# Idle products on TensorE in a six-layer kernel: more of them in three places, and the score weights of odd and even heads in turn

## The chip, the cores and the metric

The kernel runs on the 8 cores of one Trainium2 chip. Each core works on one batch row of 512 positions by 128 features, with its own copy of all weights; nothing is exchanged between cores. Cores 0 to 3 are one die, cores 4 to 7 the other. The metric is the device time of one execution in microseconds (us), set by the slowest core. TensorE has two clock levels in the records: a granted clock of 1.00 is 2.4 GHz, 0.50 is 1.2 GHz.

## The reference

Six residual layers on `x` (8 x 512 x 128, fp32), each behind a layer norm without weights:

```
x = x + 0.5 * mlp(ln(x))              # relu(x W1 + b1) W2 + b2, 128 -> 512 -> 128
x = x + latent_attention(ln(x))       # 16 heads of 64; keys, values from a latent of 32; causal softmax
x = x + 0.5 * mlp(ln(x))
x = x + 0.5 * fp4_ffn(ln(x))          # silu(gate) * up, 128 -> 352 -> 128
x = x + decayed_attention(ln(x))      # 16 heads of 8; causal softmax times a decay matrix
x = x + 0.5 * fp4_ffn(ln(x))
```

`fp4_ffn` rounds the input of each of its linear layers, and each weight, to FP4 values in blocks of 16 along the summed axis: maximum of the block, divided by 6, scale, round to the grid, scale back. Scores, softmax and sums are fp32.

## The kernel before

The program is written out by hand for each engine; an instruction starts when those ahead of it on its engine are through and its semaphores have the counts it waits for. The 512 positions are four tiles of 128, and these are two halves (`HALVES`) of two tiles each. In the layer norm VectorE makes the moments, GpSimd the power -0.5, VectorE the normalised rows; TensorE transposes them and ScalarE copies them to `nT`. fp32 matmuls appear in the trace as two passes, each with its own weight load, so n products are 2n rows; fp32 transposes are one pass.

**First MLP and the entry of the latent attention.** TensorE ends `mlp_down` of the second half, makes the score weights (`score_weights`, L1522: for each of 16 heads a product of 64 rows; the 8 even heads lie in rows 0 to 63, the 8 odd ones in rows 64 to 127), transposes the two halves (`att_turn`, L247), and makes `first_rows` (L558), `latent_rows` (L546), `first_rows` again and two projections (L539). ScalarE copies each result (L723, L706, L690) and VectorE subtracts the copy (L847, L842, L831), behind a part of the FP4 weights' quantisation (`weights`, L1458 to L1464). The first scores (`natural(0)`, L468) wait for both first rows and the latent rows.

**Attention.** A group of four heads is ten units. `natural(n)` makes the scores of unit n in one of five banks, VectorE takes maxima, ScalarE the exponentials (L655), `turn_unit(m)` transposes them five steps later (L496), VectorE or ScalarE copies them, and `values` (L524) multiplies them with the values. In the decayed attention (layer 5) VectorE and GpSimd also multiply with the decay. `natural(5)` is the first that waits for exponentials, since it takes the bank of `natural(0)` again.

**FP4 layers** (the fourth and sixth, `gated`). VectorE is busy without a gap there: it quantises the rows, then for each half the products silu(gate) * up in `fp4_quantise` (L1063 to L1094), and TensorE transposes each rounded tile (`fp4_turn_product`, L1009), ScalarE copies it, and TensorE multiplies it with the down weights (`fp4_down`, L1019). Then comes the residual on VectorE (L1143) and, after the fourth layer, the norm of the decayed attention.

**Idle products.** `warm(pe, k, bank, times)` (L193) makes `times` products of the identity with itself into a bank that nobody reads then. The table `WARM` says how many stand in which place: `half` between the two halves' transpositions at the entry of the latent attention, `x`, `halves`, `product` and `second` in the FP4 layers (`second` ahead of the second half's `fp4_turn_product`), `norm` ahead of the decayed attention's transpositions, `relu` ahead of the second MLP, and `natural`, which no call uses before the change.

Of the kernel before, what the change touches and what calls it, by code (L numbers as in the profile page):

```python
# [22 lines left out]
H = 16  # L23
G = 4
NG = H // G
LD, HD = 32, 64
# [152 lines left out]
def wait(eng, sem, count):  # L179

    if count > 0:
# [2 lines left out]

WARM = dict(start=0, half=0, x=(12, 26), halves=(7, 7), product=(12, 12), second=6,
            norm=12, natural=1, relu=8, rows=(0, 0))


def warm(pe, k, bank, times):
    for _ in range(times):
        pe.matmul(k.bank[bank][:, 0:P], k.ident[:, :], k.ident[:, :], start=True, stop=True)  # L193
# [62 lines left out]
SCORE_BANKS = (6, 1)  # L256
# [58 lines left out]
PAIR_UNITS = UNITS // 2  # L315

TURNS = (5, 6)
VALUES = 7
# [15 lines left out]
def turn_at(n):  # L334

    m = n - TURN_LAG
    return m if 0 <= m < ALL_UNITS else None
# [9 lines left out]
def spread_at(g):  # L347
    return inverse_at(g) + 2
# [13 lines left out]
def project_at(n):  # L362

    g, u = divmod(n - 4, PAIR_UNITS + 1)
    return g + 2 if u == 0 and 0 <= g < NG - 2 else None
# [74 lines left out]
def att_tensor(pe, k, s, latent, output_weights=None):  # L440
# [87 lines left out]
    def spread(count):  # L528

        pe.wait_ge(s.rx, count)  # L530
        if latent:
            wait(pe, s.yn, count - 1)
        for i in range(T):
            last = pe.transpose(k.bank[spread_bank(latent)][:, i * P:(i + 1) * P],
                                k.rspread[:, i, :, :].rearrange("p h r -> p (h r)"), k.ident[:, :])
        last.then_inc(s.bc, 1)

    def project(g, bank):
        pe.matmul(k.bank[bank][:, :], k.wqk[:, g, :], k.nT[:, :],  # L539
                  start=True, stop=True).then_inc(s.q, 1)  # L540
# [8 lines left out]
    def all_values():  # L549
        out = k.bank[VALUE_ROWS_BANKS[latent]]  # L550
        w = LD if latent else D
        for t in range(T):
            last = pe.matmul(out[:, t * w:(t + 1) * w], k.nT[:, t * P:(t + 1) * P],
                             k.wkv[:, 0, :] if latent else k.wv5[:, :], start=True, stop=True)
        last.then_inc(s.vp, 1)
# [13 lines left out]
    else:  # L569
# [4 lines left out]
        all_values()  # L574
    warm(pe, k, 0, WARM["rows"][latent])
    for n in range(LAST_STEP):
        if n < ALL_UNITS:
            natural(n)
        if latent and n == 2:
            pe.wait_ge(s.ql, 1)  # L580
            output_weights()
        if latent and n == 3:
            all_values()
        g = project_at(n) if latent else None
        if g is not None:

            pe.wait_ge(s.ql, 1 if g == 2 else 3)
            if g == 2:
                pe.wait_ge(k.act_w, 1)
            project(g, VALUES)  # L590
        m = turn_at(n)
        if m is not None:
            turn_unit(m)
        for g in range(NG - 1):
            if latent and n == spread_at(g):
                if g == 0:
                    pe.wait_ge(s.ql, NG)
                spread(g + 1)
            for a in HALVES:
                if n == values_at(g) + a:  # L600
                    values(g, a)
        if latent and n == LAST_STEP - 4:
            att_output(pe, k, s, latent, 0, range(NG - 1))
        if not latent and n == LAST_STEP - 2:
            values(NG - 1, 0)
# [541 lines left out]
def build(nc, a):  # L1147
    ctx = ExitStack()
    with ctx:
        k = Buffers()  # L1150
# [91 lines left out]
        for q in k.hquant:  # L1242
# [6 lines left out]
        wqT, wkT = cut(H // 2, P), cut(H // 2, LD)  # L1249
# [13 lines left out]
        pe_w, act_w, dve_w, w_scaled, w4q, w4t = (  # L1263
            sem(n) for n in ("pe_w", "act_w", "dve_w", "w_scaled", "w4q", "w4t"))
# [249 lines left out]
        def _(pe):  # L1514
            pe.wait_ge(made, 1)
            warm(pe, k, 0, WARM["start"])

            def score_weights(odd):

                rows = slice(odd * HD, (odd + 1) * HD)  # L1520
                for n in range(H // 2):
                    last = pe.matmul(k.bank[SCORE_BANKS[odd]][:, n * LD:(n + 1) * LD],  # L1522
                                     wqT[rows, n, :], wkT[rows, n, :], start=True, stop=True)
                last.then_inc(pe_w, 1)

            for h in HALVES:
                mlp_turn(pe, k, S[0], h)
# [5 lines left out]
                mlp_down(pe, k, S[0], h)  # L1533

            pe.wait_ge(ld_qk, 16 * 2)
            for odd in range(2):
                score_weights(odd)

            def output_weights():
                pe.wait_ge(ld_att, 16 * 3)  # L1540
# [7 lines left out]
            att_turn(pe, k, S[1], 0)  # L1548
            warm(pe, k, 2, WARM["half"])
            att_turn(pe, k, S[1], 1)  # L1550
            pe.wait_ge(picked, 2)
            att_tensor(pe, k, S[1], True, output_weights)
            warm(pe, k, 5, WARM["relu"])
            mlp_turn(pe, k, S[2], 0)
# [12 lines left out]
            for c in range(FT):  # L1567
                w = P if c < FT - 1 else FR
                last = pe.transpose(k.bank[4][0:w, c * P:(c + 1) * P],
                                    w4[:, 2 * FT * P + c * P:2 * FT * P + c * P + w], k.ident[:, :])  # L1570
# [4 lines left out]
            def gated(s, before, last):  # L1575
                warm(pe, k, 3, WARM["x"][last])
                for h in HALVES:
                    fp4_turn(pe, k, s, h)
                    fp4_gate_up(pe, k, s, h, before)
                    if h == 0:  # L1580
                        warm(pe, k, 7, WARM["halves"][last])
                warm(pe, k, 7, WARM["product"][last])
# [51 lines left out]
```

## Time and profile before

| | us |
|---|---|
| median of the runs shown (2; 225.36 to 226.26) | 225.81 |
| the profiled execution's own time | 226.46 |
| span of its slowest core, core 4 | 224.6 |
| spans of the other cores | 221.2 to 223.0 |
| outside the slowest span | 1.9 |

On core 4 TensorE is busy for 84% of the span, VectorE for 70%, ScalarE for 57%, GpSimd for 22%. A busy TensorE is not one at its peak: at half the clock the same matmuls keep it busy twice as long. The mean granted clock is 0.962 on core 4, and 0.964 to 0.977 on the others. The page's line PEclk shows it in 40 slices of 5.6 us, and the view by stretches shows it for any stretch, on any core.

### The profile page before, as it was taken

To read this page: it belongs to the slowest core of one execution; us is meant where nothing else is said; L and a number is where in the kernel's file an instruction comes from. 1 tells how busy PE (TensorE), PEld (TensorE's weight loads), DVE (VectorE), ACT (ScalarE), POOL (GpSimd) and SP (SyncE) were. 2 spreads that over 40 slices of the span, in tenths; PEclk is the share of its full clock that TensorE was granted. 3 is DMA by queue.
4 is the path that set the end of the run, shared out by engine and by line. 5 is a ranking of instruction groups with operands and counts; after the bars stand their busy time and mean duration, and the time that the engine had idled before them with its cause. 6 is when DMAs were issued, how large, how long until landed. Compare 5 with 4: busy or idle time off the path is not lost.

```text
span 224.6 us, 4619 instructions; the slowest of 8 cores (221.2 to 224.6 us)
## 1 busy us (share of the span) xinstructions
PE 188.8 (84%) x1731; PEld 150.6 (67%) x1731; DVE 157.0 (70%) x407; ACT 127.1 (57%) x397; POOL 48.8 (22%) x66
## 2 busy tenths in 40 slices
PE   0699998986899889979998689798979888898964
PEld 0488365765677669769778685576768676785853
DVE  1306879977869773528899634769596877488991
ACT  2253369893996985048333417689696988302231
POOL 4503000491000000231100112397332333111000
PEclk9999699999999999999999769769999999999999
DMA  5753059995000000000000000800000000000001
GB/s 93 185 124 89 0 113 132 132 134 163 0 6 0 1 3 3 0 3 1 0 0 3 0 0 3 208 0 6 0 3 0 3 0 3 3 0 0 1 3 47
DMA packets 8070, 8.23 MB, mean 37 GB/s; under 512 B 1584, under 2 KB 5744, under 8 KB 8048
## 3 DMA queue, kind: packets, MB, share of 16 engines
q1 hardware_dynamic: 6560, 6.62, 16.5%
q10 hardware_dynamic: 1488, 1.31, 2.3%
q8 instruction: 14, 0.23, 0.4%
q14 instruction: 8, 0.07, 0.1%
HBM read 3.74 MB, written 0.26 MB: 18 GB/s over the span
## 4 chain that ended last, share of the span: by engine, by line
PE 47%; DVE 27%; ACT 13%; issue 7%; POOL 2%; DMA 2%; POOLq 0%; SPq 0%; ACTq 0%; DVEq 0%
PE banks L496 13%; PE banks L524 8%; ACT probs L655 7%; PE banks L468 6%; PE banks L269 3%; POOL rstd L224 2%; DVE arena L1063 2%; PE banks L558 2%; DVE arena L1074 2%; PE banks L1019 2%; PE banks L477 2%; PE banks L193 2%; ACT arena L665 2%; PE banks L636 2%; DVE nrm L231 2%
## 5 line engine op out<-in xcount | busy, mean ns | idle before, releaser
L655 ACT ACTIVATE probs<-banks,nmax 128x256 f32<-128x256 f32 (+3 forms) x128 | 65.9, 534 | 3.7 <-DVE nmax L776 2.2
L496 PE MATMUL banks<-ident,probs 128*128 128x128 f32 x304 | 49.4, 286 | 11.7 <-ACT probs L655 7.6
L496 PEld LDWEIGHTS banks<-ident,probs 128*128 128x128 f32 x304 | 34.8, 146 | 16.6 <-ACT probs L655 10.9
L224 POOL TENSOR_TENSOR rstd<-ve,half_neg 128x2 f32<-128x2 f32 x12 | 8.4, 699 | 95.4 <-DVE ve L217 95.4
L193 PEld LDWEIGHTS banks<-ident 128*128 128x128 f32 x216 | 27.1, 204 | 0.8
L193 PE MATMUL banks<-ident 128*128 128x128 f32 x216 | 27.5, 287 | 0.0
L655 ACT ACTIVATION_READ_ACCUMULATOR probs<-banks,nmax 128x1 f32 x128 | 27.3, 213 | 0.0
L665 ACT ACTIVATE arena<-banks 128x512 f32<-128x512 f32 x25 | 14.9, 598 | 15.0 <-PE banks L496 14.5
L468 PE MATMUL banks<-stack,qpair 96*128 96x128 f32 (+2 forms) x64 | 21.1, 400 | 1.9 <-ACT probs L655 1.9
L779 DVE TENSOR_REDUCE nmax<-banks 128x2 f32<-128x768 f32 x16 | 15.2, 952 | 10.6 <-PE banks L477 10.6
L253 ACT ACTIVATE nT<-banks 128x256 f32<-128x256 f32 x12 | 4.6, 388 | 31.0 <-PE banks L247 30.9
L477 PE MATMUL banks<-mask,ident_b 128*128 128x256 bf16 (+1 forms) x80 | 21.5, 269 | 0.0
L468 PE MATMUL banks<-kst,stack 96*128 96x128 f32 (+2 forms) x64 | 20.1, 379 | 0.4 <-DMA stack<-qpair 0.2
L914 POOL TENSOR_TENSOR arena<-arena,decay 128x512 f32<-128x512 f32 x12 | 15.2, 1275 | 24.1 <-ACT arena L665 24.1
L782 DVE TENSOR_REDUCE nmax<-banks 128x2 f32<-128x1024 f32 x14 | 17.0, 1215 | 4.3 <-PE banks L477 4.3
L801 DVE COPY arena<-banks 128x512 f32<-128x512 f32 x27 | 18.1, 678 | 2.3 <-PE banks L496 2.3
L803 DVE TENSOR_TENSOR arena<-banks,decay 128x512 f32<-128x512 f32 (+1 forms) x28 | 16.8, 602 | 2.1 <-PE banks L496 1.8
L477 PEld LDWEIGHTS banks<-mask,ident_b 128*128 128x128 bf16 x80 | 8.0, 100 | 9.2 <-issue 5.0
L468 PEld LDWEIGHTS banks<-stack,qpair 96*128 96x128 f32 x64 | 11.2, 206 | 3.9 <-ACT probs L655 2.7
L231 DVE TENSOR_SCALAR nrm<-x,mv,rstd 128x128 f32<-128x128 f32 x24 | 7.2, 344 | 8.7 <-POOL rstd L224 8.6
L468 PEld LDWEIGHTS banks<-kst,stack 96*128 96x128 f32 x64 | 10.3, 190 | 3.7 <-issue 1.4
L996 PE MATMUL banks<-wgu,nT 128*128 128x352 f32 x32 | 10.5, 471 | 2.0 <-ACT nT L253 1.4
(148 smaller groups left out, 320.8 us busy)
## 6 DMA issues: line engine op xcount, KB each, us to landing
stack<-qpair SPq DMA_DIRECT2D x9, 256.0 KB, 7.7
decay<-in_decay SPq DMA_DIRECT2D x1, 640.0 KB
kst<-split SPq DMA_DIRECT2D x3, 192.0 KB, 3.2
qpair<-split SPq DMA_DIRECT2D x3, 192.0 KB, 3.6
w<-in_L_ffn_W SPq DMA_DIRECT2D x2, 256.0 KB, 5.3
probs<-in_L_attn_Wq ACTq DMA_DIRECT2D x1, 512.0 KB, 5.0
arena<-in_L_attn_Wout ACTq DMA_DIRECT2D x2, 256.0 KB, 4.8
stack<-qpair SPq DMA_DIRECT2D x3, 128.0 KB, 3.0
```

The costliest lines, as they stand in the source:

```text
L193: pe.matmul(k.bank[bank][:, 0:P], k.ident[:, :], k.ident[:, :], start=True, stop=True)
L468: pe.matmul(out[:, c:c + w], queries(g, j, i), keys(g, j, w), start=(h, i, c) == pieces[0], stop=False)
L477: pe.matmul(diagonal, k.ident_b[:, :], mask, start=False, stop=True).then_inc(s.nat, 1)
L496: last = pe.transpose(out[:, n * P:(n + 1) * P], k.probs[:, g % 2, 2 * (pair % 2) + h, b * P:(b + 1) * P], k.ident[:, :])
L524: last = pe.matmul(out[h * 32:(h + 1) * 32, i * P:(i + 1) * P], val, k.turned[:, g % 2, h, c:c + P], start=first, stop=final)
L655: last = act.activation(k.probs[:, g % 2, head, at:at + w], src[:, c:c + w], ACT.Exp, bias=k.nmax[:, g % 2, i, head:head + 1], accum_out=k ...
L665: act.activation(turn_places(k.turned[:, g % 2], pair % 2, v, latent), turn_source(k.bank[turn_bank(m)], v, latent), ACT.Copy).then_inc(s. ...
L779: dve.tensor_reduce(own[:, 2, :], k.banks[:, 1:3, P:4 * P], AX, ALU.max, negate=True)
L782: last = dve.tensor_reduce(own[:, 3, :], k.banks[:, 3:5, :], AX, ALU.max, negate=True)
L801: dve.tensor_copy(out, src).then_inc(s.by_dve, 1)
L803: dve.tensor_tensor(out, src, decay_places(k, v), ALU.mult).then_inc(s.by_dve, 1)
L914: pool.tensor_tensor(own, own, decay_places(k, v), ALU.mult).then_inc(s.dc, 1)
```

## The change

It makes four edits, all on TensorE. `half` goes from 0 to 5 products. `second` goes from 6 to 14, in both FP4 layers. In the decayed attention three products stand ahead of `natural(5)` and three ahead of `natural(6)`; they go to the bank of the values, which was also that of the keys' projection, so the first of them waits until VectorE has read it (`s.kl`). And the score weights are made head by head, odd after even, instead of all even ones and then all odd ones; both semaphore counts come at the end, with the last even and the last odd head.

```diff
-WARM = dict(start=0, half=0, x=(12, 26), halves=(7, 7), product=(12, 12), second=6,
-            norm=12, natural=1, relu=8, rows=(0, 0))
+WARM = dict(start=0, half=5, x=(12, 26), halves=(7, 7), product=(12, 12), second=14,
+            norm=12, natural=3, relu=8, rows=(0, 0))
...
     for n in range(LAST_STEP):
+        if not latent and n in (PAIR_UNITS, PAIR_UNITS + 1):
+
+            pe.wait_ge(s.kl, 1)
+            warm(pe, k, VALUES, WARM["natural"])
         if n < ALL_UNITS:
             natural(n)
...
-            def score_weights(odd):
-
-                rows = slice(odd * HD, (odd + 1) * HD)
+            def score_weights():
+
                 for n in range(H // 2):
-                    last = pe.matmul(k.bank[SCORE_BANKS[odd]][:, n * LD:(n + 1) * LD],
-                                     wqT[rows, n, :], wkT[rows, n, :], start=True, stop=True)
-                last.then_inc(pe_w, 1)
+                    for odd in range(2):
+                        rows = slice(odd * HD, (odd + 1) * HD)
+                        last = pe.matmul(k.bank[SCORE_BANKS[odd]][:, n * LD:(n + 1) * LD],
+                                         wqT[rows, n, :], wkT[rows, n, :], start=True, stop=True)
+                        if n == H // 2 - 1:
+                            last.then_inc(pe_w, 1)
...
-            for odd in range(2):
-                score_weights(odd)
+            score_weights()
```

TensorE's order at the entry of the latent attention (the difference; L1522 of before is L1527 now, L247 the transpositions of the halves, L193 the idle products):

```order
 L279 MATMUL banks<-w,arena 128x128 x16
-L1522 MATMUL banks<-probs 128x32 x16
-L247 MATMUL banks<-ident,nrm 128x128 x4
+L1527 MATMUL banks<-probs 128x32 x16
+L247 MATMUL banks<-ident,nrm 128x128 x2
+L193 MATMUL banks<-ident 128x128 x5
+L247 MATMUL banks<-ident,nrm 128x128 x2
 L558 MATMUL banks<-nT,wq_first 96x512
 L546 MATMUL banks<-nT,wkv 96x512
```

The five products stand between the transpositions of the first and of the second half. The 16 score products keep their place; their order among themselves does not show in such rows.

TensorE's order at the entry of the decayed attention (the difference; the row above the first + ends `natural(4)`):

```order
 L468 MATMUL banks<-stack,qpair 128x512
 L477 MATMUL banks<-mask,ident_b 128x128
-L468 MATMUL banks<-stack,qpair 128x256 x2
-L477 MATMUL banks<-mask,ident_b 128x2x128
-L496 MATMUL banks<-ident,probs 128x128 x4
+L193 MATMUL banks<-ident 128x128 x3
+L468 MATMUL banks<-stack,qpair 128x256 x2
+L477 MATMUL banks<-mask,ident_b 128x2x128
+L496 MATMUL banks<-ident,probs 128x128 x4
+L193 MATMUL banks<-ident 128x128 x3
 L468 MATMUL banks<-stack,qpair 128x128
 L468 MATMUL banks<-stack,qpair 128x384
```

The first three products stand behind `natural(4)`, ahead of `natural(5)` (L468 and L477); the other three stand behind `turn_unit(0)` (L496), ahead of `natural(6)`. In the FP4 layers the row `L193 MATMUL banks<-ident 128x128 x6` behind the first half's down products becomes one of x14, and nothing else moves. ScalarE, VectorE, GpSimd and the DMA queues keep their orders.

## Rows read from the trace of the kernel before

**Rows 1.** The page: granted clock in 40 slices, and the chain by engine.

```profile
PEclk9999699999999999999999769769999999999999
...
PE 47%; DVE 27%; ACT 13%; issue 7%; POOL 2%; DMA 2%; POOLq 0%; SPq 0%; ACTq 0%; DVEq 0%
```

**Rows 2.** Spans and mean granted clock of the cores.

```profile
core 4: 224.6 us, clock 0.962
...
core 7: 223.0 us, clock 0.965
```

**Rows 3.** Core 4 by stretches: busy us of the engines (instructions), clock, DMA.

```profile
20.10:23.50 3.40, 2.61 (x19) 1.92 (x18) 2.48 (x9) 2.14 (x8) 1.10 (x3) 1.00 0.00 1
23.50:27.00 3.50, 3.50 (x6) 1.15 (x5) 2.83 (x5) 1.19 (x2) 0.00 (x0) 0.51 0.00 0
125.90:132.80 6.90, 6.58 (x32) 6.45 (x31) 3.33 (x17) 2.32 (x6) 1.38 (x2) 0.51 0.00 0
143.00:149.80 6.80, 6.51 (x29) 5.50 (x29) 3.62 (x7) 4.69 (x17) 5.96 (x12) 0.50 0.32 75
```

**Rows 4.** Timeline of core 4, entry of the latent attention: start, us, what.

```profile
23.09 1.56 PE L558 MATMUL banks<-nT,wq_first 128*96 128x512 f32 x2 [0.52 <-issue]
...
24.43 1.32 DVE L1464 TENSOR_TENSOR wn<-w,winv 128x1120 f32<-128x1120 f32 x1
...
28.23 0.68 DVE L847 TENSOR_TENSOR stack<-banks,stack 32x512 fp32r<-32x512 f32 x1 [0.52 <-ACT stack L723]
...
28.97 0.55 PE L468 MATMUL banks<-kst,stack 96*128 96x256 f32 x2
```

**Rows 5.** Score weights alone (L1522), core 4, by stretches of 0.6 us.

```profile
18.15:18.75 0.60, 0.60 (x6) 0.60 (x6) 1.00 0.93 184
...
19.35:19.95 0.60, 0.60 (x11) 0.60 (x10) 1.00 0.27 76
```

**Rows 6.** Timeline of core 4, TensorE, end of the fourth layer.

```profile
121.70 1.50 PE L193 MATMUL banks<-ident 128*128 128x128 f32 x12
...
125.14 0.89 PE L1009 MATMUL banks<-ident,arena 128*128 128x128 f32 x6 [1.93 <-DVE arena L1094]
...
134.73 1.93 PE L558 MATMUL banks<-nT,w_first 128*96 128x512 f32 x4 [0.62 <-ACT nT L253]
```

**Rows 7.** The same on core 2.

```profile
124.99 0.89 PE L1009 MATMUL banks<-ident,arena 128*128 128x128 f32 x6 [1.93 <-DVE arena L1094]
...
127.65 2.84 PE L193 MATMUL banks<-ident 128*128 128x128 f32 x24
...
131.84 1.93 PE L558 MATMUL banks<-nT,w_first 128*96 128x512 f32 x4 [0.56 <-ACT nT L253]
```

**Rows 8.** Core 4, TensorE: first and last scores of the decayed attention.

```profile
139.02 0.48 PE L468 MATMUL banks<-stack,qpair 96*128 96x256 f32 x2
...
186.52 0.48 PE L468 MATMUL banks<-stack,qpair 96*128 96x512 f32 x1
```

**Rows 9.** Core 0, TensorE: first and last scores of the decayed attention.

```profile
137.24 0.48 PE L468 MATMUL banks<-stack,qpair 96*128 96x256 f32 x2
...
183.46 0.48 PE L468 MATMUL banks<-stack,qpair 96*128 96x512 f32 x1
```

**Rows 10.** Last down products of the program, core 4.

```profile
220.31 1.60 PE L1019 MATMUL banks<-wdn,arena 128*128 128x128 f32 x12 [0.32 <-ACT arena L1049]
```

**Rows 11.** The same on core 7.

```profile
217.32 2.89 PE L1019 MATMUL banks<-wdn,arena 128*128 128x128 f32 x12 [0.32 <-ACT arena L1049]
```

**Rows 12.** Core 1: first and last scores of the latent attention, and a stretch between.

```profile
27.13 0.56 PE L468 MATMUL banks<-kst,stack 96*128 96x256 f32 x2
...
81.38 0.48 PE L468 MATMUL banks<-kst,stack 96*128 96x512 f32 x1
...
56.00:58.00 2.00, 2.00 (x11) 1.60 (x10) 1.02 (x2) 1.65 (x6) 0.00 (x0) 0.50 0.00 0
```

**Rows 13.** Core 4: last scores of the latent attention.

```profile
81.73 0.48 PE L468 MATMUL banks<-kst,stack 96*128 96x512 f32 x1
```

## The prediction

> **What bounds the kernel now.** I read the page's chain first: TensorE holds 47% of it and VectorE 27% [rows 1], so a microsecond taken from TensorE may count, though not everywhere. The line PEclk above it says where TensorE is slow for another reason than its work: three places of lower clock, near the fifth slice and the 23rd to the 27th [rows 1]. Then come the cores: core 4 takes 224.6 us, the next one, core 7, 223.0, and the excess goes with the clock [rows 2]. The view by stretches puts the borders on core 4: 1.00 from 20.1 to 23.5, 0.51 from 23.5 to 27.0, then about 0.50 for 6.9 us from 125.9 and for 6.8 us from 143.0 [rows 3]. What the engine did before the first fall stands in the first of these rows: 2.61 us busy of 3.40, much of it narrow score products. These three places are the ones that the change fills, and a fourth edit reorders the narrow products. One of them comes again in the last layer. So every term below is what a stretch at half clock cost a core, read against a core, or a row, without it.
>
> **Entry of the latent attention (`half` 0 to 5).** Between first rows at 23.09 and the first scores at 28.97 lie 5.88 us [rows 4]; six passes of 512 columns are ahead of the last copy, most of them at half clock. At full clock four such passes of 512 columns take 1.93 us [rows 6], so six take some 2.8 and end near 25.9; with a copy of 0.6 and a subtraction of 0.68 [rows 4] behind them, and the handoffs, the scores could start at 27.3. But VectorE is in front: its weight quantisation L1464 runs until 24.43 + 1.32 = 25.75, and behind it stand three subtractions, 0.68 us each, that the scores wait for [rows 4]. Back to back they end at 25.75 + 2.05 = 27.8, with the handoff 27.9. The gain is 28.97 - 27.9 = **1.07 us**; TensorE alone would have given 1.7. The upper end, if the quantisation also moves, is 1.7; the lower is 0, if the clock still falls. The five products themselves take 10 passes of 0.112 us (12 passes 1.50 us [rows 6], 24 passes 2.84 [rows 7]), 1.1 us, in a stretch in which TensorE is idle for 0.8 of 3.4 [rows 3]. They would collide with the second half's transpositions but for the fourth edit.
>
> **Score weights in turn.** In the first 0.6 us 6 passes are touched, in 19.35 to 19.95 11 of them [rows 5]: where the tail of the even heads meets the head of the odd ones, both streams run together at the pace of one. In turn, all 32 passes can do that, and their time, about 32 times 0.1 us now, becomes some 2.0 us. TensorE is then free 1.3 us sooner, at about 20.1, and that room takes the five products (20.6 to 21.7) before the second half's rows come. On the path itself I cost it at nothing: the second half's transpositions wait for VectorE's rows either way. ScalarE gets the even heads' weights only when the odd ones are there too, at about 20.2; its six small copies take some 1.6 us and end, as I estimate, just before it has the second half's rows to copy. Without the speedup the products would push the transpositions back by up to 1.1 us: that is the other end. The Trainium skill ("TensorE: Matmul & The Clock Gate", Part 3) says that weight loads overlap matmuls in flight only when their row groups differ; the trace agrees, with 11 against 6.
>
> **End of the fourth layer (`second` 6 to 14).** The products start at 121.70 and the rounded tile's transpositions at 125.14, after 1.93 us of idling [rows 6]. Sixteen more passes at 0.112 end at 121.70 + 1.50 + 1.79 = 124.99, so 0.15 us before they are in the way. From those transpositions to the first rows of the decayed attention core 4 takes 134.73 - 125.14 = 9.59 us [rows 6]; core 2, whose clock did not fall there, takes 131.84 - 124.99 = 6.85 [rows 7]. That is **2.74 us** on core 4, in 6.8 us of low clock [rows 3], about two stretches of the length of the first; for a core with a single one I estimate half, 1.3. It counts in full, since VectorE's residual and norm wait for the down products.
>
> **Entry of the decayed attention (`natural`).** From first to last scores core 4 takes 186.52 - 139.02 = 47.50 [rows 8], core 0, at full clock there, 183.46 - 137.24 = 46.22 [rows 9]: 1.28 lost. TensorE was busy for 6.51 us at half clock meanwhile [rows 3], so it did 3.2 us less work than it could have, and some 60% of that delay was absorbed by ScalarE and GpSimd, which are the fuller engines further on. The first three products (0.7 us) lie in the wait before `natural(5)`, for exponentials; what they wait for is done by then. The other three stand behind `turn_unit(0)`, in a dense stretch, and push `natural(6)` back by 0.67 us; by the same absorption some 0.2 of that is left, with 0 and 0.67 as its ends. The term is **1.1 us** gained on core 4, and some 0.3 on a core with one low stretch.
>
> **Last layer (`second` again).** Core 4 gains nothing: its last down products ran at full clock in 1.60 us [rows 10]; core 7's took 2.89 [rows 11]. Core 7 gains up to 1.3, I take 1.2.
>
> **What stays.** No edit reaches the gap around 54 us. Core 1 was at 0.50 there and took 81.38 - 27.13 = 54.25 from first to last scores [rows 12]; core 4 was never low there (its PEclk digits are 9 [rows 1]) and took 81.73 - 28.97 = 52.76 [rows 4, 13]. So a core that is caught loses 1.5 us. Three cores were, all of them early ones; which are caught changes from one execution to the next, as the borders of the low stretches differ from core to core.
>
> **The sum.** Core 4: 224.6 - 1.07 - 2.74 - 1.1 = 219.7. Core 7: 223.0 - 1.07 - 1.3 - 0.3 - 1.2 = 219.1. All cores come close together, and the slowest one is the one that starts late and is caught at 54 us: 219.7 + 1.5 = 221.2. With the 1.9 us outside the span that makes 221.6 without and 223.1 with that catch. Three of eight caught makes it likely that one of the five late cores is, so I take **222.4**, a little nearer the upper. Against the profiled execution's own 226.46 that is 4.1 less, against the median of 225.81 it is 3.4 less, or 1.5%; that execution was a bad one, with two double stretches on its slowest core. Two per cent is about what a measurement of this kernel can tell from no change, and the line for that is 221.3.
>
> **Rivals.**
> - *The products do not hold the clock, or the gain is given back.* For it: 12 passes already stood at 121.70 and the clock fell at 125.9 all the same [rows 3, 6]. Against it: behind them TensorE idled for 1.93 us, which now is filled. If only one of the three places is mended, the time is 225.8 - 1.1 = 224.7; with none, 225.8. The clock fell behind gaps of 0.5 to 1.93 us [rows 4, 6], so short gaps do matter here. The Trainium skill ("TensorE: Matmul & The Clock Gate", the closing table "Why this matters for your kernels") has the practical rule that long idle gaps between bursts are to be avoided; these gaps are all short by it, and if only long ones counted nothing would change, 225.8. By that rule the trace does not agree. Chance 0.16, between 223.6 and 226.5.
> - *More than the sum.* No late core is caught at 54 us and VectorE's quantisation does not hold the entry: 221.6 - 0.6 = 221.0 or less. Chance 0.14 for under 221.3.
> - *The fourteen products come in the way.* The mechanism is the margin of 0.15 us ahead of the transpositions. At 0.112 us a pass they fit in 3.44 us, and from 0.123 a pass on they do not. At the lower clock a pass takes some 0.2, and 28 take 5.6: 2.2 us late, on the path, in each FP4 layer: 225.8 + 4.4 = 230.2, or 228.0 if it happens in one. It needs a low clock at 121.7, which no core shows. Chance 0.04, half of it above 2%.
>
> **How the numbers follow.** Forecast (the three places at full clock, the gap at 54 us as before), 221.3 to 223.6: 0.66; the rivals 0.16, 0.14 and 0.04. The range 221.0 to 224.6 leaves out about half of the second rival, a third of the first and the last. Faster by over 2% has the 0.14 of the second rival and a hundredth of the forecast's edge, 0.15; slower by over 2% is 0.02; the rest, 0.83, is within.
>
> **What would show it.** In the profile after, the clock is 1.00 on all cores from 20 to 30 us, from 123 to 134, from 139 to 151 and up to the last down products; if it is not, the step on that place is wrong. First rows to first scores takes 4.8 us and not 5.9; last transpositions of the fourth layer to first rows 6.85 on every core; first to last scores of the decayed attention 46.2 to 46.5, and more would mean that the six products cost what I took as absorbed. The score weights take some 2.0 us; at 3.3 the speed is not there, and the first rows start late. Transpositions that wait for products instead of VectorE would be the third rival. Some cores stay at 0.50 near 56 us. The prediction as a whole is wrong if the cores' spans do not draw together at about 219 to 221.5.

## The result, and the profile after the change

The changed kernel takes 223.9 us (median of 15 runs), the kernel before beside it 226.43 (14 runs); the ratio is 0.9886, with an interval of 0.9861 to 0.9910, so 1.1% faster. (Both medians contain a few disturbed executions of 230 to 236 us; the ratios, here and below, leave such out.) The forecast of 222.4 was 1.5 us too low, inside its range. The profiled execution took 224.01.

The page of the change, its span and the clock in 40 slices:

```profile
span 222.2 us, 4727 instructions; the slowest of 8 cores (216.3 to 222.2 us)
PEclk9999999999799999999999999999999999999999
```

All the dips of [rows 1] are gone and a single one stands near slice 11, so at 55 us. The spans and mean clocks of the cores tell more than the page of the slowest:

```profile
core 0: 217.8 us, clock 0.999
...
core 2: 222.2 us, clock 0.992
...
core 4: 220.2 us, clock 0.992
...
core 6: 216.3 us, clock 0.999
```

Before, the cores took 221.2 to 224.6 us [rows 2]. Now six take 216.3 to 217.8 and two 220.2 and 222.2. Core 2 was at 221.9 before: the slowest core of the change has gained nothing, the others 4 to 6 us each. The chip's time is its slowest core's, and so most of the gain doesn't count.

**Where the clock was low.** The view by stretches of core 0, at the entry of the latent attention, the end of the fourth layer and the entry of the decayed attention (busy us and instructions of TensorE, its weight loads, VectorE, ScalarE, GpSimd, then the clock and DMA):

```profile
20.00:30.00 10.00, 8.59 (x66) 4.76 (x64) 8.89 (x17) 5.21 (x16) 1.10 (x3) 1.00 0.15 34
...
121.00:134.00 13.00, 11.84 (x77) 8.87 (x75) 7.12 (x25) 6.79 (x16) 2.91 (x5) 1.00 0.00 1
137.00:151.00 14.00, 11.51 (x99) 9.14 (x102) 11.82 (x19) 12.98 (x47) 12.36 (x19) 1.00 0.19 44
```

These are the places of [rows 3], where core 4 was at 0.50 to 0.51. At all of them, and up to the last down products, all eight cores are at 1.00 now. Only cores 2 and 4 have a fall left during their work, of 3.4 us each, behind a gap near 50 to 55 us.

**Entry of the latent attention**, timeline of TensorE and, below, of VectorE on core 0 (start, us, what; in brackets the idle time ahead and what ended it):

```profile
17.78 1.98 PE L1527 MATMUL banks<-probs 64*128 64x32 f32 x32
19.69 0.44 PE L247 MATMUL banks<-ident,nrm 128*128 128x128 f32 x2
19.97 1.28 PE L193 MATMUL banks<-ident 128*128 128x128 f32 x10
21.76 0.44 PE L247 MATMUL banks<-ident,nrm 128*128 128x128 f32 x2 [0.52 <-DVE nrm L231]
22.72 1.07 PE L558 MATMUL banks<-nT,wq_first 128*96 128x512 f32 x2 [0.52 <-issue]
...
27.59 0.50 PE L468 MATMUL banks<-kst,stack 96*128 96x256 f32 x2 [0.37 <-DVE stack L851]
```

```profile
24.06 1.32 DVE L1468 TENSOR_TENSOR wn<-w,winv 128x1120 f32<-128x1120 f32 x1
25.42 0.68 DVE L851 TENSOR_TENSOR stack<-banks,stack 32x512 fp32r<-32x512 f32 x1
26.14 0.69 DVE L846 TENSOR_TENSOR kst<-banks,kst 32x512 fp32r<-32x512 f32 x1
26.86 0.68 DVE L851 TENSOR_TENSOR stack<-banks,stack 32x512 fp32r<-32x512 f32 x1
```

The 32 passes of the score weights take 1.98 us, the ten passes of the five products follow, and the second half's transpositions still wait for VectorE's rows and not for the products. From first rows to first scores it is 27.59 - 22.72 = 4.87 us, 4.87 or 4.88 on every core, against 5.88 on core 4 before [rows 4] and 5.39 to 5.89 on the eight. The first scores now come right behind the third subtraction, which stands back to back behind the quantisation.

**End of the fourth layer**, core 0, which answers to [rows 6, 7]:

```profile
118.80 3.29 PE L193 MATMUL banks<-ident 128*128 128x128 f32 x28
122.22 0.89 PE L1013 MATMUL banks<-ident,arena 128*128 128x128 f32 x6
123.44 1.60 PE L1023 MATMUL banks<-wdn,arena 128*128 128x128 f32 x12 [0.32 <-ACT arena L1053]
124.88 2.84 PE L193 MATMUL banks<-ident 128*128 128x128 f32 x24
```

The 28 passes end at 122.09, 0.13 us ahead of the transpositions, and the wait of 1.93 us is filled. Last transpositions to first rows of the decayed attention takes 6.84 to 6.86 us on every core. The decayed attention takes 46.28 to 46.43 us from first to last scores, against 47.50 and 46.22 [rows 8, 9]. From the last layer's transpositions to its last down products it is 2.54 or 2.55 us everywhere; before it was 2.54 to 3.72.

**The gap that split the cores.** Timelines of TensorE: the kernel before on core 4, the change on core 0, the change on core 2.

```profile
50.58 1.74 PE L524 MATMUL banks<-arena,latn 128*32 128x128 f32 x56
...
53.34 0.23 PE L477 MATMUL banks<-mask,ident_b 128*128 128x128 bf16 x1
55.57 0.60 PE L496 MATMUL banks<-ident,probs 128*128 128x128 f32 x4 [2.00 <-issue]
```

```profile
49.06 1.73 PE L524 MATMUL banks<-arena,latn 128*32 128x128 f32 x55
51.27 0.27 PE L524 MATMUL banks<-arena,latn 128*32 128x128 f32 x1 [0.47 <-issue]
51.46 0.49 PE L468 MATMUL banks<-kst,stack 96*128 96x512 f32 x1
```

```profile
50.11 1.73 PE L524 MATMUL banks<-arena,latn 128*32 128x128 f32 x55
54.58 0.27 PE L524 MATMUL banks<-arena,latn 128*32 128x128 f32 x1 [2.74 <-issue]
54.78 0.50 PE L468 MATMUL banks<-kst,stack 96*128 96x512 f32 x1
55.12 0.28 PE L477 MATMUL banks<-mask,ident_b 128*128 128x128 bf16 x1
55.20 1.06 PE L496 MATMUL banks<-ident,probs 128*128 128x128 f32 x4
```

"issue" means that TensorE waited for no other engine. Counted in TensorE's rows of the trace, the gap stands at the 699th instruction in both kernels. The change puts 20 instructions ahead of it (ten passes, each with its weight load), so the 699th is now the last of the 56 value products. Before, all eight cores had this gap, of 1.45 to 2.01 us. Now two have 0.47, four have 0.19 and two have 2.74, and behind the long one the clock falls: the four transpositions that take 0.60 elsewhere take 1.06 here. From first to last scores of the latent attention the six take 50.9 to 51.3 us, core 2 takes 54.62 and core 4 54.81.

What TensorE waited for is in the view of the DMA queues, core 2, 40 to 56 us in 40 slices: busy tenths, GB/s, and the queues with packets, MB and share.

```profile
DMA  9999999999999999999999999898999231000000
GB/s 143 128 118 164 102 148 123 123 164 97 148 128 118 164 97 154 123 118 164 97 154 118 114 156 109 132 341 278 430 410 413 88 86 45 20 0 0 0 0 0
...
q1 hardware_dynamic: 1246, 2.19, 83.5%
q8 instruction: 1, 0.02, 0.4%
...
decay<-in_decay SPq DMA_DIRECT2D x1, 640.0 KB
wattn<-in_L_attn_W_attn SPq DMA_DIRECT2D x1, 192.0 KB
```

One fetch of instructions, 16 KB on a queue of its own, falls into these 16 us. The 16 DMA engines are full all the while: first with copies of score operands, then, from 50 us, with the decayed attention's weights and decay matrix (192, 64, 640 and four times 16 KB), which SyncE had issued between 43.4 and 48 us, before the fetch starts. On the six good cores the fetch starts at 46.7 to 48.3 us, some 120 instructions ahead of the gap. On core 2 it starts at 52.0 and on core 4 at 49.8, when TensorE has already stopped; before it started at 51.0 to 53.1 on all cores, 0.4 to 1.0 us ahead of the stop. However long the gap, TensorE goes on 2.4 to 2.6 us behind the start of the late fetch in both kernels. This was a reading of the trace alone; experiments 5, 6 and 7 test it.

### The profile page after: what moved, and what is told of

It is laid out like the page before. It is cut to its first block, busy times and chain, and to the rows that moved or that the text cites. A ratio compares the mean times of both kernels' runs of the same rounds, so it can differ in the third digit from the quotient of the medians.

```text
span 222.2 us, 4727 instructions; the slowest of 8 cores (216.3 to 222.2 us)
## 1 busy us (share of the span) xinstructions
PE 188.1 (85%) x1785; PEld 150.9 (68%) x1785; DVE 156.8 (71%) x407; ACT 126.8 (57%) x397; POOL 48.8 (22%) x66
## 4 chain that ended last, share of the span: by engine, by line
PE 40%; DVE 34%; ACT 12%; issue 8%; POOL 3%; DMA 2%; POOLq 0%; SPq 0%; ACTq 0%; DVEq 0%
PE banks L496 11%; PE banks L524 9%; ACT probs L659 7%; PE banks L468 6%; PE banks L269 3%; POOL rstd L224 3%; DVE nrm L231 2%; DVE arena L1067 2%; DVE arena L1078 2%; DVE stats L205 2%; PE banks L477 2%; DMA x<-in_x 2%; PE banks L640 2%; PE banks L279 2%; DVE arena L805 2%
## 5 line engine op out<-in xcount | busy, mean ns | idle before, releaser
L496 PE MATMUL banks<-ident,probs 128*128 128x128 f32 x304 | 48.6, 283 | 10.1 <-ACT probs L659 7.7
L496 PEld LDWEIGHTS banks<-ident,probs 128*128 128x128 f32 x304 | 34.1, 144 | 15.3 <-ACT probs L659 11.4
L193 PE MATMUL banks<-ident 128*128 128x128 f32 x270 | 32.3, 275 | 0.0
L193 PEld LDWEIGHTS banks<-ident 128*128 128x128 f32 x270 | 31.5, 192 | 0.8
L468 PE MATMUL banks<-kst,stack 96*128 96x128 f32 (+2 forms) x64 | 20.9, 393 | 0.6 <-DVE stack L851 0.4
L477 PE MATMUL banks<-mask,ident_b 128*128 128x256 bf16 (+1 forms) x80 | 21.4, 267 | 0.0
L468 PE MATMUL banks<-stack,qpair 96*128 96x128 f32 (+2 forms) x64 | 19.8, 377 | 1.2 <-ACT probs L659 1.2
L468 PEld LDWEIGHTS banks<-kst,stack 96*128 96x128 f32 x64 | 10.7, 197 | 6.7 <-issue 4.7
L477 PEld LDWEIGHTS banks<-mask,ident_b 128*128 128x128 bf16 x80 | 7.9, 98 | 8.9 <-issue 4.5
L524 PE MATMUL banks<-arena,latn 128*32 128x128 f32 x320 | 10.4, 275 | 2.7 <-issue 2.7
L468 PEld LDWEIGHTS banks<-stack,qpair 96*128 96x128 f32 x64 | 10.3, 191 | 3.3 <-ACT probs L659 2.1
```

The costliest lines, as they stand in the source:

```text
L468: pe.matmul(out[:, c:c + w], queries(g, j, i), keys(g, j, w), start=(h, i, c) == pieces[0], stop=False)
L477: pe.matmul(diagonal, k.ident_b[:, :], mask, start=False, stop=True).then_inc(s.nat, 1)
L496: last = pe.transpose(out[:, n * P:(n + 1) * P], k.probs[:, g % 2, 2 * (pair % 2) + h, b * P:(b + 1) * P], k.ident[:, :])
L524: last = pe.matmul(out[h * 32:(h + 1) * 32, i * P:(i + 1) * P], val, k.turned[:, g % 2, h, c:c + P], start=first, stop=final)
```

## The experiments

Ratios are to the kernel before on the same chip; each line of the diffs stands for the whole edit unless it says otherwise. The theory at the start: the three clock places are mended as forecast, and the gap at the 699th instruction, moved by the added code, is what is left and sets the slowest core. The rivals: the slow cores come from chance low clocks unrelated to the code, or from the products themselves.

**1. Code moved, nothing else.** The kernel before, with five idle products at the start of the program, where TensorE waits anyway.

```diff
-WARM = dict(start=0, half=0, ...
+WARM = dict(start=5, half=0, ...
```

> The kernel before with one edit: five idle products at the very start of TensorE's program, where it waits for the input anyway. They do nothing for the clock later on; they only move every later TensorE instruction 20 places on in the program, as the change's five products do for all that stands behind them. Place theory (the changed kernel's gain in the latent attention comes from where TensorE's program is cut by the fetch of its instructions): first to last scores falls from 52.4-52.9 us to about 51.1 on most cores, with a gap of about 0.5 us in the long run of L524 instead of 1.9-2.0 us behind it, and a few cores have a gap of 2.7 us there and 54-55 us; the low clocks near 21-24, 125, 141 and 217 us stay as before. Since those stay, and the slowest core is one with the long gap, the time is 225 to 227 us, the same as before. Clock theory (the gain there is from the clock alone): first to last scores stays at 52.4-54.3, the gap at 2.0, the time 226 us.

Measured: 227.35 us, ratio 1.0066 (1.0028 to 1.0103): slower. Core 0's timeline:

```profile
49.80 1.74 PE L524 MATMUL banks<-arena,latn 128*32 128x128 f32 x56
55.01 0.49 PE L468 MATMUL banks<-kst,stack 96*128 96x512 f32 x1 [3.47 <-issue]
```

The gap has moved to right behind the value products and lasts 3.06 to 3.62 us on seven cores (core 2, whose fetch started at 51.1, two microseconds ahead of the stop, waits for 1.02 us there, for ScalarE by the trace). The attention takes 54.1 to 55.5 us on the seven and 51.8 on core 2. So 20 instructions that do nothing move the gap and change its length: that part of the theory held. The size and sign did not: I had expected the small gap on most cores. Where the gap lies in the code doesn't settle how long it is.

**2. The entry alone**: `half` and the order in turn (`second` 6, `natural` 0).

```diff
-WARM = dict(start=0, half=0, ..., second=6,
+WARM = dict(start=0, half=5, ..., second=6,
...
-            for odd in range(2):
-                score_weights(odd)
+            score_weights()
```

> The kernel before with the edits at the entry of the latent attention alone: half 0 to 5 and the score weights in turn. Clock theory: no low clock near 20-27 us on any core, first rows to first scores 4.87 us as in the changed kernel instead of 5.4-5.9, low clocks near 125, 141 and 217 us as before; 1.0 us gained, time about 225.3. Place theory adds the split of the latent attention: most cores 51.1 us from first to last scores, one or two of eight 54.7, so the slowest core gains 1.0 from the entry and loses 0.5 in the latent attention, time 225 to 226.5.

Measured: 224.22 us, ratio 0.9900 (0.9863 to 0.9938). No low clock from 20 to 27 us, and 4.87 us from first rows to first scores. The gap is 2.7 to 3.0 us, with a low clock behind it, on cores 1, 2, 4 and 7 (spans 222.2 to 223.5); of the other four (218.6 to 220.2) core 3 has 0.48 us and the rest none. The attention takes 54.8 to 55.2 us on the first four and 50.5 to 51.3 on the others. So in the change the gap of 2.7 us comes with the entry's edits, the only ones ahead of it in the program. The time lies 0.8 us or more below both expectations, and the record does not show why.

**3. `second` alone**, in both FP4 layers.

```diff
-WARM = dict(..., second=6,
+WARM = dict(..., second=14,
```

> The kernel before with second 6 to 14 alone. Clock theory: full clock near 125 us and near 217 us on all cores; last transpositions of the fourth layer to first rows 6.85 us everywhere, last down products 2.54 us from their transpositions to their last start; the slowest core gains 1.2 to 2.7 in the fourth layer and 0 to 1.2 in the last, time 223.5 to 224.5. Rival (the products come in the way of the rounded tile): the gap ahead of those transpositions ends with a product and not with VectorE, and the time is 226 or more. The gap near 53 us stays at 2.0 us on all cores, as nothing ahead of it has moved.

Measured: 223.77 us, ratio 0.9888 (0.9836 to 0.9941). The two stretches take 6.84 to 6.85 and 2.54 to 2.55 us on every core, as in the change. The program ahead of the gap is that of before; six cores have a gap of 1.46 to 2.12 us, and on cores 4 and 6, whose fetch started at 49.4 and 51.0, there is none, where 2.0 us on all had been expected.

**4. The decayed entry alone** (the loop's four added lines, and 3 for 1 in the table).

```diff
+        if not latent and n in (PAIR_UNITS, PAIR_UNITS + 1):
+            pe.wait_ge(s.kl, 1)
+            warm(pe, k, VALUES, WARM["natural"])
```

> The kernel before with the three products ahead of natural(5) and of natural(6) in the decayed attention alone. Clock theory: full clock from 139 to 151 us on all cores, no 6.8 us stretch; first to last scores 46.2 to 46.5 us on all cores. Since a single low stretch cost under 0.3 us there, the time falls only when the slowest core would have had a double one: 0 to 1.1, time 225.5 to 226.5. Rival (the products ahead of natural(6) are on the path): first to last scores 46.9 us or more, time 226.5 to 227.2.

Measured: 225.21 us, ratio 0.9971 (0.9937 to 1.0006). From first to last scores 46.2 to 46.5 us, at full clock. A gain of 0.65 us, which the interval doesn't tell from none. The gap is 1.18 to 2.38 us on six cores and absent on two: even with nothing moved ahead of it, it differs from one execution to the next.

Alone, the entry gave 1.0%, `second` 1.1% and the decayed entry 0.3%, together 2.4%; all at once gave 1.1%. Half of the sum went missing; experiments 5 and 6 looked for it at the gap.

**5. The change, with the loads held back.** SyncE waits until the latent attention has made the exponentials of its units before it loads the decayed attention's weights and decay matrix. They are needed some 75 us later.

```diff
             att_sync(sp, k, S[1])
+            sp.wait_ge(S[1].ex, 2 * UNITS)
 
             load(sp, wattn[:, :], a["L1_attn_W_attn"], ld_l4)
```

> The changed kernel with one wait more on SP: the loads of the fifth layer's weights and of its decay table (960 KB), which now run until about 54 us, are issued only when the latent attention's 20th unit has its exponentials. Queue theory (the fetch of TensorE's next instructions, which starts at 52 us on the slow cores and at 45 to 48 on the others, is held up behind these loads): no core has the gap of 2.7 us in the run of L524, none has a low clock near 55 us, first to last scores of the latent attention is 50.5 to 51.2 us on all cores, the cores' spans are 216 to 218.5, and the time is 220.0 to 220.5, 1.6% below the change. Rival (the fetch is asked for late, whatever the queues do, or is held up by the copies of the score operands, which run until 50 us anyway): one or two cores of eight keep the gap, slowest span 221 to 222, time 223.5 to 224.

Measured: 220.53 us, ratio 0.9762 (0.9737 to 0.9786): faster than both kernels. All spans lie between 216.5 and 218.4 us. The DMA view of core 0, 40 to 56 us, and its timeline:

```profile
DMA  9999999999999899998997400000000000000000
...
q8 instruction: 1, 0.02, 0.7%
```

```profile
49.65 1.73 PE L524 MATMUL banks<-arena,latn 128*32 128x128 f32 x55
51.84 0.27 PE L524 MATMUL banks<-arena,latn 128*32 128x128 f32 x1 [0.46 <-issue]
52.04 0.50 PE L468 MATMUL banks<-kst,stack 96*128 96x512 f32 x1
```

The DMA engines fall idle at about 49 us, every fetch starts at 44.5 to 48.9 us, no core has more than 0.47 us of gap, none has a low clock near 55 us, and the attention takes 50.5 to 51.2 us on all. Nothing waits for the late loads.

**6. The kernel before, with the same wait.**

> The kernel before with the same later issue of the fifth layer's loads and nothing else. Queue theory: the gap of 2.0 us near 53 us goes or shrinks to under 0.5 us on all cores, first to last scores 50.5 to 51.2 us instead of 52.4 to 54.3, the clock stays full near 55 us, and the low clocks near 22, 125, 141 and 217 us stay: 1.9 to 3 us gained on the slowest core, time 223 to 224. Rival: the gap stays at 2.0 us, time 226.

Measured: 222.63 us, ratio 0.9881 (0.9858 to 0.9905). Core 0's timeline has the value products and what follows back to back:

```profile
49.50 1.74 PE L524 MATMUL banks<-arena,latn 128*32 128x128 f32 x56
51.17 0.50 PE L468 MATMUL banks<-kst,stack 96*128 96x512 f32 x1
```

The time is 0.4 us below the expected 223 to 224. No core has the gap (attention 50.6 to 51.8 us), while the low clocks at the entry and in the fourth to sixth layers stay (spans 218.7 to 221.3, mean clock 0.971 to 0.985). One line on SyncE gives as much as the whole change on TensorE, and the two add: 0.9881 and a further 1.2% to 0.9762.

**7. The change with the score weights in the old order**, once as it is and once with the loads held back (the last hunk of the change undone).

```diff
-            score_weights()
+            for odd in range(2):
+                score_weights(odd)
```

> The changed kernel with the score weights in the old order, all even heads and then all odd ones. By the theory that the in-turn order makes the room for the five products: the score weights take 3.1 us from first to last start instead of 1.7, the products run from about 3.8 to 4.9 us behind the first score product, into the time of the second half's rows, and the first rows (L558) start 5.8 us behind it instead of 4.94; full clock there all the same. Cost 0.8 to 0.9 us against the changed kernel, time 224.3 to 224.8 with 223.9 for the change. Rival (the order is worth nothing, VectorE's rows come later anyway): first rows 4.94 us behind the first score product and the time as the change's.

> The changed kernel with the fifth layer's loads issued later and the score weights in the old order, all even heads and then all odd ones. With the instruction fetch out of the way this is the clean test of the order. Theory (VectorE's quantisation decides the entry, and the order is worth nothing): first rows 5.55 us behind the first score product instead of 4.94, but first scores 9.8 us behind it as in the changed kernel, no gap in the run of L524, time 220.3 to 220.8, the same as with the order in turn (220.53). Rival (the order in turn keeps the clock or saves time elsewhere): a low clock near 20 us or a time of 221.5 or more.

Measured, as it is: 225.27 and 225.74 us, too few runs for a ratio. With late loads: 220.98 us, ratio 0.9806 (0.9784 to 0.9827). Core 0 of the latter:

```profile
17.22 3.34 PE L1527 MATMUL banks<-probs 64*128 64x32 f32 x32
20.49 0.44 PE L247 MATMUL banks<-ident,nrm 128*128 128x128 f32 x2
20.77 1.28 PE L193 MATMUL banks<-ident 128*128 128x128 f32 x10
21.89 0.38 PE L247 MATMUL banks<-ident,nrm 128*128 128x128 f32 x2
22.79 1.07 PE L558 MATMUL banks<-nT,wq_first 128*96 128x512 f32 x2 [0.52 <-issue]
...
27.04 0.50 PE L468 MATMUL banks<-kst,stack 96*128 96x256 f32 x2
...
51.19 0.27 PE L524 MATMUL banks<-arena,latn 128*32 128x128 f32 x1 [0.74 <-issue]
```

The products now stand in the way: the second transpositions have no wait in front of them, and the first rows start 5.57 us behind the first score product instead of 4.94. Yet the first scores start 9.82 us behind it, with and without the late loads, as in the change (9.81), because VectorE holds them. So the 0.8 to 0.9 us that the first expectation put on the entry did not come. A cost comes out later: the attention takes 51.6 to 52.0 us against 50.5 to 51.2 in experiment 5. The last row shows where more than half of it lies: ahead of the 699th instruction there are 0.47 to 1.03 us on all eight cores, 0.77 in the mean, where no gap had been expected; experiment 5 has at most 0.47 and experiment 10 at most 0.54, 0.29 in the mean. The fetches start at 47.7 to 49.9 us, none of them behind the stop. Core 7 also fell to the lower clock at 20.8 us and started its scores 11.09 us behind. Against experiment 10, on the same chip and with a ratio of 0.9762, the old order costs 0.4%, the two intervals just touching. As it is, a gap of 3.2 to 3.3 us hit three of eight cores (spans 221.4 to 224.0).

**8. `second` at 20.**

```diff
-            ..., second=14,
+            ..., second=20,
```

> The changed kernel with second 14 to 20. It prices the margin behind the fourteen products. By the sum of the prediction 12 more passes of 0.112 us, 1.34 us, end 1.2 us behind the rounded tile in each of the two FP4 layers, on the path: 2.4 us slower, time 226.2 to 226.5 with 223.9 for the change, and the idle time ahead of L1013 ends with nothing. Rival (the transpositions have slack): under 1 us slower.

Measured: 225.84 us, ratio 0.9981 (0.9947 to 1.0015), 0.95% worse than the change, some 2.1 us. Core 0's timeline:

```profile
117.27 4.63 PE L193 MATMUL banks<-ident 128*128 128x128 f32 x40
121.73 0.82 PE L1013 MATMUL banks<-ident,arena 128*128 128x128 f32 x6
...
151.02 0.86 PE L524 MATMUL banks<-arena,v 128*32 128x128 f32 x24 [1.46 <-issue]
```

The products now run right up to the transpositions, which no longer wait for VectorE. Between the two halves' transpositions lie 7.03 us and not 6.00 (7.04 and 6.06 in the last layer): some 1.0 us on the path twice. The six further products are 12 passes of 0.112 us, 1.34 us in all; 1.03 of it came onto the path. The 14 products used the wait up, and the margin of 0.13 us was real. The decayed attention also took 47.0 to 47.4 us, 0.7 to 1.1 more, so that the six cores without a long gap at the 699th instruction took 219.2 to 220.7 us, 2.7 more in the mean than in the change; the ratio, over more executions, gives 2.1. The trace shows the way of this second loss, which is no fetch. On each core one of SyncE's three issues of the keys' copies (L957, L960) takes 1.1 to 2.1 us instead of 0.6; GpSimd gets the keys (L904) 5.6 to 5.9 us behind the first scores instead of 4.8 to 5.0, and so multiplies with the decay later; and the first value products (the last row) start 0.7 to 1.1 us later, 1.1 on core 0. Why the issue takes longer was not tested.

**9. The change again, and the entry without its products under late loads.** The first is the change unedited, on the chip of experiments 1 to 4; the second is experiment 5 with `half=0`:

```diff
-WARM = dict(start=0, half=5, ...
+WARM = dict(start=0, half=0, ...
```

> The changed kernel again, unedited, beside the next three on one chip. All theories: ratio to the kernel before 0.986 to 0.991; one to three cores of eight with a gap of 2.7 us in the run of L524 and a low clock behind it, and these are the slowest.

> The changed kernel with the later loads and without the five products between the halves' transpositions, the score weights still in turn. Theory (the products hold the clock, the order alone does not): a low clock of 3.4 us near 20 to 24 us on all cores, first scores 10.8 us behind the first score product instead of 9.8, time 1.0 us more than with them, 221.3 to 221.8. Rival (the shorter run of score products is enough): full clock there and 220.5.

The change: 223.42 us, ratio 0.9878 (0.9834 to 0.9923). This time cores 3 and 4 had the gap (2.46 and 2.74 us, spans 221.4 and 221.3), the others took 216.9 to 218.3. Which cores are hit changes, and in one of its other executions, of 220.49 us, none seems to have been: all eight spans are 216.0 to 218.1 us at a clock of 0.997 or more. That is the time of experiment 5, reached without holding the loads back. Without the five products: 221.45 us, ratio 0.9819 (0.9793 to 0.9844), so 0.6%, or 1.3 us, worse than experiments 5 and 10. The clock fell for 3.4 us on all eight cores, from a time between 20.5 and 23.4 us, and on core 0 first rows to first scores was 5.88 us again. Without the five products the program ahead of the 699th instruction is as long as before, and no core has a gap there, so that the products' own worth may be a little more. The term of the entry, 1.07 us, was of the right size.

**10. Products ahead of `natural(5)` only**, with late loads.

```diff
-        if not latent and n in (PAIR_UNITS, PAIR_UNITS + 1):
+        if not latent and n == PAIR_UNITS:
```

> The changed kernel with the later loads and with the three products ahead of natural(5) alone, not those ahead of natural(6). Theory (their delay is absorbed): first to last scores of the decayed attention stays at 46.2 to 46.5 us, full clock there, time 220.3 to 220.8. Rival (they cost 0.2 to 0.67 us on the path): 0.2 to 0.7 less in that stretch and in the time. Second rival (three are too few): a low clock near 138 to 145 us on some cores.

Measured: 220.06 us, ratio 0.9762 (0.9740 to 0.9784), as experiment 5. The decayed attention takes 46.2 to 46.5 us at full clock. The three products ahead of `natural(6)` cost nothing that shows, and aren't needed.

## Why the prediction came out as it did

**The clock, three places: right, each with its number.** Entry: 4.87 us from first rows to first scores, against 4.8; VectorE's quantisation is the floor, as argued, and of TensorE's 1.7 us only 1.0 arrives. Fourth layer: 6.84 to 6.86 against 6.85 forecast. Decayed attention: 46.28 to 46.43 against 46.2 to 46.5. Last layer: 2.54 everywhere. The rival in which the clock isn't held falls. The Trainium skill ("TensorE: Matmul & The Clock Gate", the closing table "Why this matters for your kernels") asks that long idle gaps be avoided; if only long ones counted, these products should have brought nothing, and the trace does not agree: with gaps of 0.5 to 1.93 us ahead the clock fell [rows 4, 6], filled it stayed (experiments 3 and 9).

**The score weights in turn: right in size, and right that the order costs or gives nothing at the entry.** 3.34 us became 1.98, against 2.0 forecast, and the old order moves the first rows by 0.6 us and the first scores by none. What I missed is the 0.4% that it is worth by what comes later, more than half of it at the 699th instruction.

**The margin of 0.15 us** was 0.13 with no core late. Experiment 8 gave the price of overstepping it, 1.03 us in each layer.

**The cost of the products ahead of `natural(6)`**, taken as 0.2 us, was nothing (experiment 10); here the lower end was right.

**What stays: this step failed.** It said that no edit reaches the gap around 54 us and that a core caught there loses 1.5 us. Both are wrong. The gap was there on all eight cores before, 1.45 to 2.01 us of it, also on core 4, whose 52.76 us served as the reference without a catch; I had only counted the low clock behind it. And the edits do reach it: they add 20 instructions ahead of it, which moved it to another product and made it 0.19 or 0.47 us on six cores and 2.74 us on two. A core that is hit loses 3.7 us (54.6 to 54.8 against 50.9 to 51.3), not 1.5. So the six others beat the forecast for an uncaught core (a span of 219.7) by 2 to 3 us, while the slowest took 222.2 where 221.2 was forecast. The two errors have opposite signs. That 223.9 lies within the range, 1.5 us from the forecast, is therefore partly luck; it lies 0.3 above the 223.6 up to which the forecast's own case went, in the band of the first rival, whose mechanism the clock rules out. The sentence that the spans draw together at 219 to 221.5 was wrong for seven cores of eight: six were below and one above.

**Where the expected gain went.** Cleared of the gap, the change is worth 1.2% (0.9762 against 0.9881), with spans that draw together at 216.5 to 218.4. On the kernel as it stands, the parts gave 1.0, 1.1 and 0.3% one by one and 1.1% together: the six good cores gained 4 to 6 us each, and the slowest is one whose instructions came late. But the gap alone does not account for the missing half, as the change is worth only 1.2% without it too. The parts' own intervals are wide (0.35 to 0.5% either way), each was measured with the gap as it fell out, and the time is that of the slowest core; what share each of these has was not tested.

**What stays open.** Why the fetch starts some 120 instructions ahead on some cores and only after the stop on others, in the same execution. Holding the loads back removed the late ones on all eight cores of each of the five kernels tried, so the loads' backlog is shown as a cause that they need; what share the score operands' copies have, which still fill the DMA engines until about 49 us, was not tested. Holding back does not remove the short waits of up to 1.03 us at the same instruction. Nor was it tested why these are longer with the old order, or why SyncE's issue takes longer in experiment 8.

## What to carry to other kernels

Fill TensorE's waits ahead of work on the path with idle products up to the measured wait and no further: here they were free up to it and held the clock, and beyond it most of their time came onto the path. Look at every core's stretches before costing an edit: a gap marked "issue" with no releaser and a busy DMA row may be a late fetch of instructions, which any edit ahead of it moves. Hold bulk loads that are needed much later back from such places, and add a kernel with the code moved and nothing else to the experiments, since here it alone was worth 0.7%.

## What the hardware showed that I had not expected

- **TensorE can run out of instructions.** One 16 KB fetch, late behind loads of 960 KB, left gaps of 1.18 to 3.62 us in the middle of a straight program. The Trainium skill ("Runtime: NRT & Kernel Launch", "Instruction fetch mechanics") says that each engine fetches its program in blocks of 16 KiB through a queue of its own and that the cost of crossing into the next is mostly hidden. By the trace the size agrees, and it was hidden at the fetches behind 57 us, where the DMA engines were idle, but not at this one.
- **It is a matter of when the fetch starts.** In experiment 1 a fetch 2 us ahead of the stop left no gap of its own on core 2, and fetches that started behind the stop left 3.06 to 3.62 us on the others; before, those that started 0.4 to 1.0 us ahead of it left 1.45 to 2.01. In all runs TensorE went on 2.3 to 2.6 us behind the start of a late fetch.
- **A long gap does not always lower the clock.** Behind 3.06 to 3.21 us cores 3, 5 and 7 of experiment 1 kept 1.00, behind 2.0 us cores 1, 2 and 3 of the kernel before fell to 0.50.
- **Passes in different rows of the array run together**: 32 passes of 64 rows in 1.98 us in turn (experiment 5) against 3.34 us one kind after the other (experiment 7 with late loads), with nothing else changed.
